# Second attention of a two-layer transformer kernel: another order of TensorE's transposes, attended products and score tiles, and a later start of the expert loads

### What does this kernel compute?

```python
x = x + _L0_attn_ref(_layernorm(x), wq, wk, wv, wo)            # 32 heads of 128
x = x + _L0_ffn_ref(_layernorm(x), gate_t, up_t, down_t, ...)  # 1792 hidden
x = x + _L1_attn_ref(_layernorm(x), w_qkv, b_qkv, w_out, b_out)
x = x + _L1_ffn_ref(_layernorm(x), A, B, Wr)

def _L1_attn_ref(x, w_qkv, b_qkv, w_out, b_out):
    ...
    scores = jnp.einsum('bqhd,bkhd->bhqk', q, k) * scale
    scores = scores + alibi[None, :, None, :]
    scores = jnp.where(causal[None, None, :, :], scores, jnp.float32(-1000000000.0))
    attn = jax.nn.softmax(scores, axis=-1)
    out = jnp.einsum('bhqk,bkhd->bqhd', attn, v).reshape(B, S, D)
    return jnp.einsum('bsd,od->bso', out, w_out) + b_out

def _L1_ffn_ref(x, A, B, Wr):
    scores = xf @ Wr.T
    top_vals, top_idx = jax.lax.top_k(scores, TOPK)
    ...
    h = jnp.einsum('nd,krd->nkr', xf, A)
    out = jnp.einsum('nkr,kdr->nd', h * G[:, :, None], B)
```

### What was edited?

On the sync queue one wait is added ahead of the expert loads: that the stacked keys of all eight read backs have landed. On TensorE `turn` and `attend` are cut into single matmuls, and `step` calls them, and the score tiles, in an interleaved order. The attended products of the high part now wait for the rounding on ScalarE alone, those of the low part for the subtraction on VectorE. On VectorE the split of one operand ahead of the first chunk, that of step 14, is made a step later.

```diff
@@ -1689,6 +1689,7 @@
 
         sp.wait_ge(query_out, 2 * 16 * 2 * CHUNKS1)
         sp.wait_ge(keys_out, 2 * 16 * 2 * CHUNKS1)
+        sp.wait_ge(stacked_k_in, 16 * DMAS_K * 2 * CHUNKS1)
         moe.fetch_down(sp, (0, 1))
         sp.wait_ge(side_made, side_count(CHUNKS1 - 1, 2))
         moe.fetch_down(sp, (2, 3))
@@ -1818,7 +1819,10 @@
                 pe.wait_ge(moe.scores_read, 1)
             product(nc, last_banks[t], [x[:, t * P:(t + 1) * P] for x in attended], [x[:] for x in wo], True, True).then_inc(last_made, 1)
 
-        def score(cu, u, i):
+        def score(scoring, i):
+            if not scoring:
+                return
+            cu, u = scoring
             n, b, j = STEPS1 * cu + u, u // HPC, u % HPC
             if i == 0 and j == 0:
 
@@ -1828,34 +1832,45 @@
             nc.tensor.matmul(ps_score[:, i % 2, 0:P * (i + 1)], stacked_q[:, b, j // 2, j % 2, i * P:(i + 1) * P],
                              stacked_k[:, b, j // 2, 0:P * (i + 1)], start=True, stop=True).then_inc(score_made, 1)
 
-        def turn(cu, u, t):
-
+        def turn(turning, t, blocks):
+
+            if not turning:
+                return
+            cu, u = turning
             n = STEPS1 * cu + u
-            if t == 0:
-                wait(pe, exp_done, 4 * n + 4)
-            wait(pe, turned_split, 3 * n - 2 + t)
-            for k in ((t,) if t < 2 else (2, 3)):
-                for i in range(k, QT):
-                    at = SCORE_AT[i] + k * P
-                    to = KEY_AT[k] - TURNED_AT[t] + (i - k) * P
-                    last = nc.tensor.transpose(ps_turn[:, t, to:to + P], probs[:, u % 4, at:at + P], m.ident[:])
-            last.then_inc(turned, 1)
-
-        def attend(cu, u, part):
-
+            if 0 in blocks:
+                if t == 0:
+                    wait(pe, exp_done, 4 * n + 4)
+                wait(pe, turned_split, 3 * n - 2 + t)
+            of_tile = [(k, i) for k in ((t,) if t < 2 else (2, 3)) for i in range(k, QT)]
+            for block in blocks:
+                k, i = of_tile[block]
+                at = SCORE_AT[i] + k * P
+                to = KEY_AT[k] - TURNED_AT[t] + (i - k) * P
+                mm = nc.tensor.transpose(ps_turn[:, t, to:to + P], probs[:, u % 4, at:at + P], m.ident[:])
+                if block == len(of_tile) - 1:
+                    mm.then_inc(turned, 1)
+
+        def attend(attending, part, k):
+
+            if not attending:
+                return
+            cu, u = attending
             n, b, j = STEPS1 * cu + u, u // HPC, u % HPC
-            if part == 0:
-                if j == 0:
-                    wait(pe, side_read, side_count(cu, 3) if b else side_count(cu - 1, 11))
-                wait(pe, attend_read, n)
-                wait(pe, turned_split, 3 * n + 3)
-            for k in range(QT):
-                last = nc.tensor.matmul(
-                    ps_attend[0:2 * HD1, k * P:SEQ], values[:, b, k, j].rearrange("p h d -> p (h d)"),
-                    probsT[part][:, u % 2, KEY_AT[k]:KEY_AT[k] + SEQ - k * P],
-                    start=part == 0 and k == 0, stop=part == 1 and k == QT - 1)
-            if part == 1:
-                last.then_inc(attend_made, 1)
+            if k == 0:
+                if part == 0:
+                    if j == 0:
+                        wait(pe, side_read, side_count(cu, 3) if b else side_count(cu - 1, 11))
+                    wait(pe, attend_read, n)
+                    wait(pe, turned_hi, 3 * n + 3)
+                else:
+                    wait(pe, turned_split, 3 * n + 3)
+            mm = nc.tensor.matmul(
+                ps_attend[0:2 * HD1, k * P:SEQ], values[:, b, k, j].rearrange("p h d -> p (h d)"),
+                probsT[part][:, u % 2, KEY_AT[k]:KEY_AT[k] + SEQ - k * P],
+                start=part == 0 and k == 0, stop=part == 1 and k == QT - 1)
+            if part == 1 and k == QT - 1:
+                mm.then_inc(attend_made, 1)
 
         def turn_gathered(cu, u, c, s):
 
@@ -1895,21 +1910,25 @@
 
         def step(c, s):
             scoring, turning, attending = unit(c, s, 3), unit(c, s, 1), unit(c, s, 0)
-            if turning:
-                turn(*turning, 0)
-                turn(*turning, 1)
-            if scoring:
-                score(*scoring, 0)
-                score(*scoring, 1)
-            if turning:
-                turn(*turning, 2)
-            if attending:
-                attend(*attending, 0)
-            if scoring:
-                score(*scoring, 2)
-                score(*scoring, 3)
-            if attending:
-                attend(*attending, 1)
+            turn(turning, 0, [0, 1])
+            attend(attending, 0, 0)
+            score(scoring, 0)
+            attend(attending, 0, 1)
+            score(scoring, 1)
+            turn(turning, 0, [2])
+            attend(attending, 0, 2)
+            turn(turning, 0, [3])
+            attend(attending, 0, 3)
+            attend(attending, 1, 0)
+            turn(turning, 1, [0])
+            attend(attending, 1, 1)
+            turn(turning, 1, [1])
+            attend(attending, 1, 2)
+            turn(turning, 1, [2])
+            attend(attending, 1, 3)
+            turn(turning, 2, [0, 1, 2])
+            score(scoring, 2)
+            score(scoring, 3)
             if s % 4 == 0 and unit(*earlier(c, s, 1)[:2], 0):
                 turn_gathered(*earlier(c, s, 1)[:2], c, s)
             if result_period(c, s) is not None:
@@ -2048,9 +2067,9 @@
 
             if side1 in ("query", "keys"):
                 add_bias(c1, s1)
-            if side1 in ("query", "keys") and isinstance(c1, int) and c1 < 0:
+            if side1 in ("query", "keys") and isinstance(c1, int) and c1 < 0 and s1 < STEPS1 - 2:
                 split_operand(c1, s1)
-            if side2 in ("query", "keys") and not (isinstance(c2, int) and c2 < 0):
+            if side2 in ("query", "keys") and not (isinstance(c2, int) and c2 < 0 and s2 < STEPS1 - 2):
                 split_operand(c2, s2)
             if scoring:
                 mask(*scoring, 0)
```

### Where does the old version spend its time?

One profiled execution on the slowest core, in us unless ns is written; L12 is line 12 of the kernel. 1 busy time (PEld: TensorE's weight loads), 2 busy tenths in 40 slices (PEclk: granted clock), 3 DMA queues, 4 the chain that ended last, 5 costly groups with the idle time before them and its releaser, 6 DMA issues.

```text
span 1503.2 us, 25443 instructions
## 1 busy us (share of the span) xinstructions
PE 1433.1 (95%) x7696; PEld 1195.1 (80%) x7696; DVE 1009.5 (67%) x2538; ACT 857.5 (57%) x2184; POOL 555.7 (37%) x484
## 2 busy tenths in 40 slices
PE   5899999999999999999988999999789999988999
PEld 4788888888888888888867888888567777776787
DVE  7776667766777667666656333344688889889742
ACT  2676566655566556665653332220589989988310
POOL 5474464644645456454240000023161314116500
PEclk9999999999999999999999999999899999999999
DMA  4010110100100001000021111114434435461000
GB/s 171 8 50 15 29 43 21 28 21 28 35 21 28 28 28 35 14 28 7 1 71 43 63 60 45 42 36 78 75 84 76 96 69 102 78 144 57 1 22 35
DMA packets 37517, 71.97 MB, mean 48 GB/s; under 512 B 4993, under 2 KB 5377, under 8 KB 36865
## 3 DMA queue, kind: packets, MB, share of 16 engines
q1 hardware_dynamic: 29664, 55.35, 11.8%
q0 software_dynamic: 7776, 15.73, 7.1%
HBM read 60.58 MB, written 10.49 MB: 47 GB/s over the span
## 4 chain that ended last, share of the span: by engine, by line
PE 80%; ACT 6%; DVE 6%; issue 4%; DMA 2%; POOL 1%; DVEq 0%; ACTq 0%; SPq 0%; POOLq 0%
PE ps_up L66 9%; PE ps_up L65 9%; PE ps_up L64 9%; PE ps_gate L64 8%; PE ps_gate L66 8%; PE ps_gate L65 8%; PE ps_out L64 5%; PE ps_out L66 5%; PE ps_out L65 5%; PE ps_out L556 4%; PE ps_up L1853 2%; ACT a_probs L2123 2%; PE ps_out L1841 2%; PE ps_gate L1828 2%; ACT a_probsT_hi L2132 2%
## 5 line engine op out<-in xcount | busy, mean ns | idle before, releaser
L822 ACT ACTIVATE a_probs<-a_probs,a_least 128x512 f32<-128x512 f32 (+3 forms) x256 | 143.0, 560 | 162.2 <-DVE a_least L683 157.2
L405 POOL TENSOR_TENSOR a_rotated<-a_by_cos,a_by_sin 128x512 f32<-128x512 f32 x80 | 103.7, 1296 | 224.9 <-DVE a_by_sin L706 222.7
L691 DVE TENSOR_TENSOR a_probsT_lo<-ps_out,a_probsT_hi 128x512 fp32r<-128x512 f32 (+3 forms) x256 | 118.5, 484 | 67.9 <-ACT a_probsT_hi L830 66.7
L830 ACT CAST a_probsT_hi<-ps_out 128x512 fp32r<-128x512 f32 (+3 forms) x256 | 101.5, 427 | 92.4 <-PE ps_out L556 91.6
L2123 ACT ACTIVATE a_probs<-a_probs,a_least 128x128 f32<-128x128 f32 (+3 forms) x256 | 142.2, 560 | 3.4 <-issue 1.6
L1992 DVE CUSTOM_DVE_ANT_0 a_probs<-ps_gate,a_causal 128x128 f32<-128x128 f32 (+3 forms) x256 | 117.1, 486 | 33.6 <-PE ps_gate L1828 20.7
L882 ACT ACTIVATE a_probs<-a_probs,a_inverse 128x128 f32<-128x128 f32 (+3 forms) x256 | 123.1, 553 | 9.6 <-DVE a_inverse L724 8.6
L415 POOL TENSOR_TENSOR a_query_lo<-a_rotated,a_query_hi 128x512 fp32r<-128x512 f32 x64 | 82.7, 1292 | 107.8 <-ACT a_query_hi L842 107.8
L683 DVE CUSTOM_DVE_ANT_0 a_probs<-ps_out,a_causal 128x512 f32<-128x512 f32 (+2 forms) x192 | 101.2, 551 | 29.6 <-PE ps_out L66 29.6
L64 PE MATMUL ps_up<-a_wo_hi,a_attended_hi 128*128 128x512 f32 x278 | 113.4, 408 | 2.3 <-issue 1.4
L64 PE MATMUL ps_gate<-xT_hi,a_wq_hi 128*128 128x512 f32 x256 | 108.9, 425 | 1.6 <-DVE a_values_lo L719 1.6
(11 more groups left out here) (279 smaller groups left out, 4082.5 us busy)
## 6 DMA issues: line engine op xcount, KB each, us to landing
a_raw<-in_wq SPq DMA_DIRECT2D x36, 256.0 KB, 2.7
a_raw<-in_wo SPq DMA_DIRECT2D x36, 256.0 KB, 2.6
a_stacked_q<-a_spill_q POOLq DMA_DIRECT2D x48, 128.0 KB, 4.5
a_stacked_k<-a_spill_k POOLq DMA_DIRECT2D x24, 256.0 KB, 4.6
f_raw<-in_gate SPq DMA_DIRECT2D x14, 256.0 KB, 2.7
f_raw<-in_up SPq DMA_DIRECT2D x14, 256.0 KB, 2.9
f_raw<-in_down SPq DMA_DIRECT2D x14, 256.0 KB, 3.5
a_raw<-in_wk SPq DMA_DIRECT2D x12, 256.0 KB, 2.8
```

The costliest lines, as they stand in the source:

```text
L691: nc.vector.tensor_tensor(probsT[1][:, t % 2, 0:w], ps_turn[:, t % 2, 0:w], probsT[0][:, t % 2, 0:w].bitcast(F32), ALU.subtract).then_inc( ...
L822: nc.scalar.activation(tile, tile, ACT.Exp, bias=least[:, slot, i:i + 1], scale=-1.0, accum_out=total[:, slot, i:i + 1]).then_inc(exp_done, 1)
```

### What were the times without the change?

| | |
|---|---|
| time before, median of 3 runs | 1504.5 us (1502.46 to 1506.17) |
| the profiled execution | 1505.23 us, span 1503.2 us |
| TensorE matmul busy | 1433.1 us (95%) |
| VectorE busy | 1009.5 us (67%) |
| ScalarE busy | 857.5 us (57%) |
| GpSimd busy | 555.7 us (37%) |
| transposes of the probabilities (L1841) | 640, idle before them 5.2 us in all |
| score tiles (L1828) | 256, idle before them 21.9 us in all |

### What was expected?

The prediction took TensorE to set the pace narrowly in the second attention, ahead of ScalarE and VectorE. From 1504.5 us it took 13 us (0.2 us in each of 64 steps) and 3.5 us, giving 1488 us, range 1474 to 1502.

### Faster or slower?

The kernel now needs 0.88% more time.

| | before | after |
|---|---|---|
| median time | 1505.34 us (4 runs, 1502.46 to 1506.68) | 1519.09 us (4 runs, 1514.48 to 1520.08) |
| profiled execution | 1505.23 us, span 1503.2 us | 1518.4 us, span 1516.4 us |
| ratio of after to before | | 1.0088, 95% interval 1.0062 to 1.0114 |

The change makes the kernel slower by 13.75 us.

The account below looks back on a forecast made before the run.

Parts of the forecast that it names:

- TensorE saves 0.3 to 0.4 us a step by interleaving: Second attention, TensorE: long streams between short transposes hide weight loads, at most 0.75 us a step, 0.3 to 0.4 expected.
- ScalarE and VectorE take only part of the gain back: Second attention: their waits for later-ending transposes take back part, leaving 0.2 us a step, 13 us over 64 steps.
- a floor of 4.3 us a step: Second attention: with ScalarE and VectorE busy nine tenths, a 4.78 us step cannot go below about 4.3 us.
- The loop as the strongest way to the other side: Late transposes delay ScalarE's rounding, two exponentials and the next step's transposes: about 5.0 us a step, 1517 us; slower 0.11.
- Holding the expert loads back removes the 3.93 us of idle time: Before the score tile needing the last stacked keys: expert loads no longer run beside their read back, gaining 3.5 us once.
- The expert weights are needed much later: Expert loads held back on the sync queue: their weights are needed only some 50 us later.

### Why was the prediction wrong?

The main cause: the change puts the later transposes of a step behind nearly all attended products, and ScalarE must round them before it can take the two exponentials that the next step's first transposes wait for. (The second of three parts ends behind seven of the eight products, the third stands behind all eight.) In a step with little side work the last transposes start 2.50 us after the first instead of 1.01 us, and the step takes 5.43 us instead of 4.27 us. With TensorE's old order put back and all else of the change kept, the kernel took 1500.1 us instead of 1519.1 us. With only the last three transposes and two score tiles moved behind the products, and no alternation, it took 1513.9 us; with the alternation kept and the last transposes started 0.75 us earlier, 1506.0 us. Lateness alone, then, makes 13.75 of the 19 us. TensorE's wait early in the step for ScalarE's copy of the unit before is a smaller part: with two score tiles moved ahead of it the kernel took 1515.3 us.

- **TensorE saves 0.3 to 0.4 us a step by interleaving: wrong, the first step that failed.** It saves 0.10 us (2.85 instead of 2.95 us) in a step where nothing waits, and nothing in a step with little side work (3.07 us without idle time, instead of 2.96 us). I took the rate of a 512-column product, 0.22 us, as what every stream could reach, 2.2 us for the step's 5,120 columns. But each of its 22 matmuls has weights of its own. In a stretch of 50 us of before with ten steps' transposes, these are load groups (columns: busy us of the group, mean ns of one load, idle time before them):

```profile
L1841 PEld LDWEIGHTS ps_out<-ident,a_probs 128*128 128x128 f32 x100 | 11.6, 140 | 1.4 <-issue 0.2
...
L1828 PEld LDWEIGHTS ps_gate<-a_stacked_k,a_stacked_q 128*128 128x128 f32 x40 | 6.3, 189 | 2.9 <-DVE a_least L1992 2.4 <-issue 0.4
...
L1853 PEld LDWEIGHTS ps_up<-a_probsT_hi,a_values 128*32 128x32 f32 x40 | 4.3, 109 | 1.9
```

  In a step where nothing waits the loads (PEld) were busy for 2.43 of 2.95 us before (first line) and, spread among the products, for 2.64 of 2.85 us after (second line):

```profile
core 0: us, PE busy (x) PEld busy (x) DVE busy (x) ACT busy (x) POOL busy (x), PEclk, DMA share, GB/s
1315.85:1318.80 2.95, 2.95 (x23) 2.43 (x22) 2.64 (x9) 2.95 (x11) 0.00 (x0) 1.00 0.36 135
...
1228.96:1231.81 2.85, 2.85 (x23) 2.64 (x22) 2.25 (x8) 2.07 (x7) 0.00 (x0) 1.00 0.00 0
```

  So 0.75 us was never there to be hidden: by these rows my estimate of the most it could be is 0.3 us, 2.95 less 2.64. That the loads are the limit is argued from the rows; no run changed the loads alone. A 32-column load took 109 ns and a 128-column one 140 ns, so the small products' loads are hardly cheaper. The Trainium skill, TensorE: Matmul & The Clock Gate, section "Back-to-back issue gap", says that in a stream of load and matmul pairs the spacing is set by both; this trace agrees: where a transpose and a 384-column product alternate, the pair takes 0.28 us (1230.39 to 1230.67), and its 512 columns alone would take 0.22 us.
- **ScalarE and VectorE take only part of the gain back: wrong, and this sets the sign.** I used their busy share, nine tenths, as a floor of 4.3 us a step. The 4.78 us that I multiplied it with is one step, lighter than the mean (4.90 us). And such a floor holds for their amount of work, not for its order. The way round through TensorE and ScalarE is longer: 2.64 us to the rounding, 1.24 us of roundings and a copy, 1.43 us of exponentials and 0.12 us to the next transposes give 5.43 us. All three engines became less busy in the same 50 us (TensorE 45.87 instead of 47.79 us, ScalarE 43.67 instead of 44.72 us, VectorE 43.79 instead of 44.80 us).
- **The loop as the strongest way to the other side, 5.0 us a step and 1517 us: the mechanism was right, its condition wrong, and that the size came out so near was partly luck.** I gave slower a chance of 0.11. Steps that had taken 4.3 to 4.8 us take 5.1 to 5.6 us, and the time is 1519 us. I compared the loop with one step of 4.78 us and asked for a ScalarE "already behind", 0.25 us for each of 64 steps. In fact ScalarE waits for the transposes, 0.25 and 0.32 us in a step with little side work, and the loop is 5.43 us long there. Light steps lose 0.75 to 1.16 us and the heaviest wins 0.61 us (6.18 to 5.57 us); that this comes to 0.3 us for the mean step (4.90 to 5.21 us) is not what I had added up. The light steps were the ones to compare: they ran at 4.3 us, so the loop could bind there at once. The Trainium skill, TensorE: Matmul & The Clock Gate, section "Step-by-step: what each phase is for", says that matmuls stay in program order and only weight loads are pulled ahead; the trace agrees, as TensorE idles 0.73 us before the first transposes at 1217.79, although the first score tile behind them waits only for VectorE, whose last mask had ended at 1217.14, and as the load for the transpose that starts at 1230.39 began at 1230.15.
- **Holding the expert loads back removes the 3.93 us of idle time, for 3.5 us: right in mechanism, and of no worth with the new order.** The slopes land in 5.4 us instead of 12.7 us and the idle time is gone. In TensorE's old order the rest of the change, this wait among it, gains 5 to 6 us (1500.1 against 1505.3 to 1506.3 us), of which 4.55 us lie in the eight steps around that idle time. In the new order the kernel takes 1519.2 us without the wait and 1519.1 us with it.
- **The expert weights are needed much later: right.** In the change the last of the first four loads landed at 1353.1 us, and the first product that reads them starts at 1408.7 us. With the loads started at the old time again, the kernel took 1519.2 us, the same as with the later start.

The sum, then: 5 to 6 us gained by the rest and 19 us lost by the order, where 3.5 and 13 us of gain were forecast. What stays open: how the 5.8 us between the early interleaved order and the old one divide between its later transposes (1.75 instead of 1.01 us after the first) and its attention work, longer in the light step (3.07 instead of 2.96 us) and shorter where nothing waits (2.88 us). Of the 19 us, the 5.2 us between the run with late transposes alone (1513.9 us) and the change are explained only in part, by the wait for the copy.

### What carries over to other kernels?

Before matmuls are reordered in a pipeline over several engines, follow the way round from the first result that another engine needs, through that engine's queue, back to the instruction that waits for it, and add up its length in the new order; compare it with the shortest steps, not with the mean. Issue first what feeds the engine that is nearly full, and let products whose results are needed later stand behind it. Before counting on hiding weight loads behind streams, look at how long the loads themselves take, which the profile lists as rows of their own: here they left 0.3 us by estimate, not 0.75 us.

### What did the runs show of the hardware?

The attended products' weights are 32 columns wide and their loads took 108 to 109 ns; the transposes' loads, 128 columns of float32, took 140 ns, and the score tiles', 128 columns, 189 ns. A quarter of the columns cost over half of the time, so many narrow matmuls are dear in loads. I had not expected the loads to fill nine tenths (2.64 of 2.85 us) of the interleaved attention work, where nothing waits.
